# A two-stage fusion layer in fp32: parameters and masks on VectorE, split of the second weight among gating and last products

### What is the reference?

```python
# h: (16, 160, 1024): 128 rows of taps and 32 rows of text for each of 16 channels
dt = exp(log_dt); A = -exp(inv_A_real) + 1j * A_imag; dtA = A * dt
Cc = (B * C) * (exp(dtA) - 1) / A                    # C comes from x
V = exp(dtA[:, :, None] * arange(1024))
K = 2 * einsum('chn,hnl->chl', Cc, V).real            # (16, 128, 1024)
h = concatenate([K, txt], axis=1)
block_mask = mask.reshape(32, 32, 32, 32).sum(axis=(1, 3)) > 0      # blocks of 32 x 32
h = h + layernorm(h) @ (attn_w * repeat(block_mask)).T
y = layernorm(h)
# gate is (8, 16): a row per batch of two channels; A_eff, B_eff: the gated low-rank pair
h = h + y @ ffn_w + bias + (y @ A_eff.T) @ B_eff.T + (y @ A_shared.T) @ B_shared.T
```

### What does the change do?

The two exponentials of the parameters (`exps`, `exps_less_one`) move from GpSimd to VectorE, ahead of and between the first mask sums; GpSimd waits for them and does the raw turns after the last mode parameters. ScalarE centres weight tiles 0 and 1 ahead of the sines. Masks are loaded one tile earlier relative to the weights; the order of mask sums, weight tiles, statistics of tiles 0 and 1 and mode transposes in the head is new, as is the order of tables and factors in tiles 2 to 4. Four of the eight chunks of the second weight (NEARLY = 4) are split in tile T1 - 2 among the gating, behind buffers laid out anew (bl_c in eight pieces, bq_hi and bq_lo elsewhere). d_t becomes two buffers, statistics from tile T1 + 2 on write to `spare`, and statistics and normalizations near the seam come earlier. The loads of the up weight are interleaved with the hops of the following tiles. At the last tile VectorE takes the low parts of two tiles ahead of the residual addition. The core of the diff:

```diff
-        bl_c = [place(f"bl_c{i}", [P, OPB // 2, NLORA, RANK], F32, o) for i, o in enumerate((X0 + 2 * KB, S0))]
-        b_tr = place("b_tr", [P, 2, NQR, P, OPB // 2], F32, S0 + 8 * KB)
-        BQ = (S0, X0 + 2 * KB)
-        bq_hi = [place(f"bq_hi{i}", [P, D], F32R, BQ[i]) for i in range(2)]
-        bq_lo = [place(f"bq_lo{i}", [P, D], F32R, BQ[i] + 4 * KB) for i in range(2)]
+        Q1 = X0 + 38 * KB
+        bl_c = [place(f"bl_c{c}", [P, NLORA, RANK], F32, o + 2 * KB * (c % 2))
+                for c, o in enumerate((X0 + 2 * KB, X0 + 2 * KB, X0 + 6 * KB, X0 + 6 * KB, S0, S0, Q1, Q1))]
+        b_tr = place("b_tr", [P, 2, NQR, P, OPB // 2], F32, S0 + 4 * KB)
+        bq_hi = [place(f"bq_hi{i}", [P, D], F32R, o) for i, o in enumerate((Q1, X0 + 2 * KB))]
+        bq_lo = [place(f"bq_lo{i}", [P, D], F32R, o) for i, o in enumerate((S0, X0 + 6 * KB))]
...
-        d_t = place("d_t", [P, D], F32, X0 + 10 * KB)
-        assert at["end"] <= X0 + 14 * KB
+        assert at["end"] <= X0 + 10 * KB
+
+        d_t = [place(f"d_t{i}", [P, D], F32, o) for i, o in enumerate((X0 + 10 * KB, X0 + 2 * KB))]
+        spare = place("spare", [P, D], F32, X0 + 6 * KB)
...
+        NEARLY = 4
...
+        def low_tiles(g):
+
+            return {T1: (), TILES - 1: (g - 1, g), TILES: ()}.get(g, (g - 1,))
...
+            nat2(T1 + 3)
+            sp.wait_ge(gemm_ok, T1)
+            for i in range(2):
+                sp.wait_ge(up_out[i], 64)
+            sp.wait_ge(bi_out, 32)
+            up_load(0)
+            store_mid(T1 - 1)
+            hop(T1 + 2)
+            up_load(1)
+            nat2(T1 + 4)
+            hop(T1 + 3)
+            up_load(2)
+            hop(T1 + 4)
+            store_out(T1)
+            up_load(3)
+            for g in range(T1 + 2, TILES + 1):
...
-            pool.wait_ge(par_in, 48)
-            exp_parts(G, then, fused, W(1), XW, W(5), W(6), W(7), pint[:, :])
-            fused(W(8), W(7), 1.0, pint[:, :].bitcast(F32), ALU.add, ALU.mult, XW)
+            pool.wait_ge(exp_ok, 1)
...
-            then(G.tensor_scalar(A(9), A(8), dt, -1.0, ALU.mult, ALU.mult))
-            exp_parts(G, then, fused, A(9), N, A(5), A(6), A(7), pint[:, 0:N])
-            tk = pint[:, 0:N].bitcast(F32)
-            then(G.tensor_tensor(A(11), A(7), tk, ALU.mult))
-            fused(A(11), tk, -1.0, A(11), ALU.add, ALU.add)
-
-            pool.wait_ge(k_ev, 1)
-            pool.wait_ge(etab_ok, 1)
-            raw_turns(0)
-
+            pool.wait_ge(expm_ok, 1)
             pool.wait_ge(sin1_ok, 1)
...
+                rest = d_t[0] if t < T1 + 2 else spare
+                if t == T1 - 1:
+                    act.wait_ge(q_in[0], 64)
+                if t == T1 + 2:
+                    act.wait_ge(up_out[1], 64)
+                then(S.activation(rest[:, :], h_t[t % NH][:, :], ACT.Copy, scale=-1.0 / D, accum_out=sc[:, f, 0:1]))
+                then(S.activation(rest[:, :], h_t[t % NH][:, :], ACT.Square, bias=sc[:, f, 0:1], accum_out=sc[:, f, 1:2]))
...
+            center(0)
+            center(1)
             act.wait_ge(turn1_ok, 1)
             S.activation(par[:, 2, 0:N], par[:, 4, 0:N], ACT.Sin, scale=TWO_PI)
             S.activation(par[:, 3, 0:N], par[:, 4, 0:N], ACT.Sin, scale=TWO_PI / 2).then_inc(sin1_ok, 1)
-            center(0)
-            center(1)
             hi_weight(0)
             center(2)
             hi_weight(1)
-            stats(0)
             center(3)
             hi_weight(2)
-            modes_out(0, 4, 0, 1)
+            modes_out(0, 4, 0)
             center(4)
             hi_weight(3)
             hi_tile1(0)
-            stats(1)
+            center(5)
             hi_tile1(1)
-            center(5)
+            center(6)
             hi_weight(4)
-            center(6)
+            center(7)
             hi_weight(5)
-            center(7)
+            modes_out(4, 2, 1)
             hi_weight(6)
             hi_weight(7)
-            modes_out(4, 2, 1, 0)
-            waves(0, second=False)
+            stats(0)
+            stats(1)
+            waves(0)
...
+            def weight_hi(n):
+                j = W2_ORDER[n]
+                if n == 0:
+                    act.wait_ge(w2_in, 64)
+                    act.wait_ge(fd_ev, 2 * KC)
+                    act.wait_ge(bi_out, 32)
+                if n == NEARLY:
+                    act.wait_ge(bg_ps, 2 * NQR)
+                if j == 0:
+                    act.wait_ge(up_out[0], 64)
+                S.activation(w2_hi[:, j, :], w2_raw[:, j, :], ACT.Copy).then_inc(w2_hi_ok, 1)
...
+                    up_hi(0)
+                    up_hi(1)
+                    stats(g)
+                    up_hi(2)
                     normal(T1)
                     up_hi(3)
...
+                        if n < 4 + NEARLY:
+                            weight_hi(n - 4)
...
+                if g == T1 - 2:
+                    stats(T1 - 1)
...
                     hi_tile2(T1)
                     normal(T1 + 1)
-                    act.wait_ge(w2_in, 64)
-                    for n, j in enumerate(W2_ORDER):
-                        act.wait_ge(fd_ev, 2 * KC)
-                        act.wait_ge(bg_ps, 2 * NQR)
-                        act.wait_ge(bi_out, 32)
-                        if j < 2:
-                            act.wait_ge(up_out[0], 64)
-                        S.activation(w2_hi[:, j, :], w2_raw[:, j, :], ACT.Copy).then_inc(w2_hi_ok, 1)
-                    hi_tile2(T1 + 1)
-                    stats(g)
                 if g + 3 >= T1:
                     stats(g + 3)
                 if g == T1 - 1:
-                    normal(g + 3)
+                    for n in range(NEARLY, KC):
+                        weight_hi(n)
+                        if n == KC - 2:
+                            normal(g + 3)
+                    hi_tile2(T1 + 1)
...
+            def exp_parts(src, k, r, p, two_k):
+
+                then(V.tensor_scalar(k, src, 1.0 / math.log(2.0), MAGIC, ALU.mult, ALU.add))
+                then(V.tensor_scalar(k, k, MAGIC, None, ALU.subtract))
+                then(V.scalar_tensor_tensor(r, k, -LN2_HI, src, ALU.mult, ALU.add))
+                then(V.scalar_tensor_tensor(r, k, -LN2_LO, r, ALU.mult, ALU.add))
+                then(V.tensor_scalar(p, r, 1.0 / math.factorial(7), None, ALU.mult))
+                for n in range(6, 0, -1):
+                    then(V.scalar_tensor_tensor(p, p, 1.0 / math.factorial(n), r, ALU.add, ALU.mult))
+                then(V.tensor_scalar(two_k, k, 127.0, 2.0 ** 23, ALU.add, ALU.mult))
+
+            def exps():
+                dve.wait_ge(par_in, 48)
+                exp_parts(W(1), W(5), W(6), W(7), pint[:, :])
+                V.scalar_tensor_tensor(W(8), W(7), 1.0, pint[:, :].bitcast(F32), ALU.add, ALU.mult).then_inc(exp_ok, 1)
+
+            def exps_less_one():
+                dve.wait_ge(exp_ok, 1)
+                then(V.tensor_scalar(A(9), A(8), par[:, 8, N:XW], -1.0, ALU.mult, ALU.mult))
+                exp_parts(A(9), A(5), A(6), A(7), pint[:, 0:N])
+                tk = pint[:, 0:N].bitcast(F32)
+                then(V.tensor_tensor(A(11), A(7), tk, ALU.mult))
+                V.scalar_tensor_tensor(A(11), tk, -1.0, A(11), ALU.add, ALU.add).then_inc(expm_ok, 1)
...
+            exps()
             mask_sums(0)
+            exps_less_one()
             mask_sums(1)
             mask_weight(0)
             mask_sums(2)
@@ -1040,27 +1079,26 @@
             lo_weight(0)
             mask_sums(4)
             mask_weight(3)
-            lo_weight(1)
             dve.wait_ge(den_ok, 1)
             V.reciprocal(A(14), A(14)).then_inc(recip_ok, 1)
+            lo_weight(1)
             mask_sums(5)
             mask_weight(4)
             lo_weight(2)
+            mask_sums(6)
+            mask_weight(5)
             lo_weight(3)
             lo_tile1(0)
-            mask_sums(6)
-            mask_weight(5)
-            lo_tile1(1)
             mask_sums(7)
             mask_weight(6)
+            lo_tile1(1)
+            mask_weight(7)
             lo_weight(4)
-            mask_weight(7)
+            turns(0)
             lo_weight(5)
+            lo_weight(6)
+            lo_weight(7)
             newton(0)
-            lo_weight(6)
-            newton(1)
-            turns(0)
-            lo_weight(7)
             for g in range(8):
                 c_out(g)
             add_rows1(0)
...
+                    newton(g)
                     lo_tile1(g + 1)
                     for n in range(4, 2 * NQR):
                         up_lo(n)
+                        if n < 4 + NEARLY:
+                            weight_lo(n - 4)
...
                     newton(T1 + 1)
                     lo_tile2(T1)
-                    for n, j in enumerate(W2_ORDER):
-                        dve.wait_ge(w2_hi_ok, n + 1)
-                        V.tensor_tensor(w2_lo[:, j, :], w2_raw[:, j, :], w2_hi[:, j, :].bitcast(F32), ALU.subtract)\
-                         .then_inc(w2_lo_ok, 1)
```

(129 more changed lines are left out.)

16 lines of the change are left out of this document (7 added, 9 removed).

### What does the profiler show before the change?

The page is one execution under the profiler, slowest core; times in us unless marked ns, Lnnn a source line. Parts: engine busy times, 40 slices in busy tenths (PEclk is TensorE's granted clock), DMA queues, the critical chain, the costliest instruction groups (busy, mean ns, idle before and its releaser), DMA issues.

```text
span 660.5 us, 8346 instructions
## 1 busy us (share of the span) xinstructions
PE 583.8 (88%) x3182; PEld 500.4 (76%) x3182; DVE 399.4 (60%) x652; ACT 299.5 (45%) x510; POOL 103.3 (16%) x167
## 2 busy tenths in 40 slices
PE   0596997799889899999989966869899999999995
PEld 0585885688778778888855855859788989998994
DVE  4566689699799897634454865324444644654512
ACT  0775336725825733435653945142353443443310
POOL 7882033015114112033100000000000000000000
PEclk9997999989989999999989987979999999999998
DMA  8640113222432535399315752733345344345211
GB/s 324 233 151 0 65 49 110 96 95 96 132 123 97 156 125 161 102 321 329 115 50 109 206 115 65 186 102 96 96 128 138 118 130 138 116 143 144 68 62 64
DMA packets 52661, 85.16 MB, mean 129 GB/s; under 512 B 5147, under 2 KB 38299, under 8 KB 52494
## 3 DMA queue, kind: packets, MB, share of 16 engines
q1 hardware_dynamic: 50414, 80.44, 39.8%
q10 hardware_dynamic: 2208, 4.19, 1.9%
HBM read 42.67 MB, written 31.47 MB: 112 GB/s over the span
## 4 chain that ended last, share of the span: by engine, by line
PE 45%; DVE 18%; ACT 13%; DMA 12%; SPq 6%; issue 3%; POOL 2%; DVEq 0%; ACTq 0%
PE acc L1261 11%; PE acc L1263 10%; PE acc L1262 10%; DMA h_t<-mid_x 7%; SPq L331 6%; ACT d_t L667 4%; PE side L1286 4%; ACT d_t L666 3%; DMA q_t<-d_t 3%; ACT d_t L674 2%; PE tp L1238 2%; DVE dT L931 2%; DMA out_dram<-h_t 1%; PE side L1377 1%; DVE rtmp L1002 1%
## 5 line engine op out<-in xcount | busy, mean ns | idle before, releaser
L1261 PE MATMUL acc<-w_hi,d_hi 128*128 128x512 f32 (+2 forms) x640 | 249.8, 390 | 20.5 <-DVE d_lo L908 7.1
L1263 PE MATMUL acc<-w_hi,d_lo 128*128 128x512 f32 (+2 forms) x640 | 240.3, 375 | 0.0
L1262 PE MATMUL acc<-w_lo,d_hi 128*128 128x512 f32 (+2 forms) x640 | 239.9, 375 | 0.0
L1261 PEld LDWEIGHTS acc<-w_hi,d_hi 128*128 128x128 f32 x640 | 124.2, 194 | 42.2 <-issue 12.9
L1263 PEld LDWEIGHTS acc<-w_hi,d_lo 128*128 128x128 f32 x640 | 123.3, 193 | 21.3
L1262 PEld LDWEIGHTS acc<-w_lo,d_hi 128*128 128x128 f32 x640 | 124.1, 194 | 11.1
L666 ACT ACTIVATE d_t<-h_t 128x1024 f32<-128x1024 f32 x40 | 42.4, 1060 | 109.8 <-DMA h_t<-mid_x 103.4
L931 DVE STREAM_TRANSPOSE dT<-q_t 128x1024 f32<-128x1024 f32 x20 | 45.4, 2272 | 71.2 <-DMA q_t<-d_t 71.2
L714 ACT ACTIVATE kst<-side 128x512 f32<-128x512 f32 x32 | 18.8, 598 | 70.2 <-PE side L1286 70.1
L576 POOL TENSOR_TENSOR ltmp<-c_im,lead 128x1024 f32<-128x1024 f32 x12 | 23.8, 1987 | 166.9 <-DVE left L1026 166.9
L667 ACT ACTIVATE d_t<-h_t,sc 128x1024 f32<-128x1024 f32 x40 | 46.1, 1152 | 1.3
(11 more groups left out here) (183 smaller groups left out, 798.0 us busy)
## 6 DMA issues: line engine op xcount, KB each, us to landing
q_t<-d_t SPq DMA_DIRECT2D x80, 128.0 KB, 3.4
out_dram<-h_t SPq DMA_DIRECT2D x19, 512.0 KB, 2.7
taps<-kst SPq DMA_DIRECT2D x16, 512.0 KB, 3.4
h_t<-taps SPq DMA_DIRECT2D x16, 512.0 KB, 3.4
mid_x<-h_t SPq DMA_DIRECT2D x16, 512.0 KB, 2.8
h_t<-mid_x SPq DMA_DIRECT2D x16, 512.0 KB, 4.0
m_nat<-in_L_attn_mask_dram SPq DMA_DIRECT2D x8, 512.0 KB, 6.7
w_nat<-in_L_attn_weight_dram SPq DMA_DIRECT2D x8, 512.0 KB, 5.4
```

The costliest lines, as they stand in the source:

```text
L1261: mm(dst, l_hi, r_hi, start=start, stop=False)
L1262: mm(dst, l_hi, r_lo, start=False, stop=False)
L1263: return mm(dst, l_lo, r_hi, start=False, stop=stop)
```

### What were the times without the change?

| | before |
|---|---|
| device time, median of 3 (us) | 658.04 (657.05 to 663.14) |
| profiled execution: its own time, span (us) | 662.49, 660.5 |
| TensorE busy (us, share) | 583.8, 88% |
| VectorE busy | 399.4, 60% |
| ScalarE busy | 299.5, 45% |
| GpSimd busy | 103.3, 16% |
| mean granted TensorE clock | 0.965 |

### What was expected?

The kernel was taken as bound by TensorE (584 of 660 us busy). Gains of 4.5 + 2 + 11 + 1 = 18.5 us, less 2.5 us for extra work in the gating, gave 16 us: 642 us, range 633 to 652.

### What happened to the run time?

Change in run time: -3.7%.

| | before | after |
|---|---|---|
| device time, median (us) | 660.12 (657.05 to 663.14, 4 runs) | 636.29 (634.47 to 636.67, 4 runs) |
| ratio of after to before | | 0.9634, 95% interval 0.9577 to 0.9691 |
| profiled execution, span (us) | 660.5 | 634.8 |
| TensorE busy | 583.8 | 574.8 |
| VectorE busy | 399.4 | 405.6 |

The account below looks back on a forecast made before the run.

Parts of the forecast that it names:

- the three places: Where TensorE is made to wait: the head, the seam between the two halves (about 365 to 450 us), the last products.
- every term of the sum but the first: Sum 4.5 + 2 + 11 + 1 us, less 2.5; the first is the head's 4.5 us from an earlier first weight transposition.
- 4.5 + 2 = 6.5 us: Head: 4.5 us from the first weight transposition starting earlier, 2 us from the wait at the last mode transposes.
- 2 us of the 5.3 us wait in front of the last mode transposes: Head: the wait is set by VectorE's queue more than GpSimd's; only 2 us counted, as the queue stays long.
- The estimate of 3 to 4 us for each exponential on VectorE: Head: 3 to 4 us for each of the two, one instruction per step, both ahead of the first masked weight.
- 9 + 2 = 11 us: Seam: 9 of the row transposition's 12 us, by half the split, earlier statistics and two d_t; 2 us at first products.
- 2.5 for the extra work in the gating: Gating: a loss of 2.5 us for VectorE's and ScalarE's extra work inside it, taken off the sum.
- The named wait: Seam: row transposition waits 12.0 us in two pieces of 6 us for VectorE's subtraction; 9 us to be taken back.
- 1 of 3.7 us: Tail: the last low parts go ahead of the residual additions, taking 1 us off 3.7 us.
- The rival of the prediction: Head and gating: exponentials delay VectorE's masks, weight splits stall the last gating products, waits only move: 660 us; within 1%: 0.09.

### Why the time came out where it did, and where the prediction was right and wrong

The change made the kernel 23.8 us faster (660.12 to 636.29 us, ratio 0.9634). The prediction was 642 us with a range of 633 to 652, faster by over 1% with a chance of 0.87; that was a gain of 16 us. The time and the three places were right. The mechanism was right for the first part of the head and wrong for half of the seam, and every term of the sum but the first was mis-sized.

**The main cause is that short instructions no longer stand behind long ones in the queues of VectorE and ScalarE at the seam, where the first product ends and the second begins (14.1 us with the last gated tile), and that the parameters' exponentials left GpSimd in the head (9.2 us). The last tile gave 3.5 us.** These are leads in the two traces: how much earlier VectorE starts the same tile's residual addition. TensorE's instructions are as many as before (3,182 matmuls). With the exponentials alone back on GpSimd the kernel took 644.43 us, 8.1 more; with one residual addition alone behind the second weight's split 640.00 us, 3.7 more.

**Head: predicted 4.5 + 2 = 6.5 us, measured 9.2 in the trace; with the head as before the kernel took 647.47 us, 11.2 us more.** The prediction had the first weight transposition start near 16 instead of 20.49 us, for 4 to 5 us. It started at 15.74 us, and TensorE's first 128x512 product matmul at 34.02 instead of 37.92 us, 3.9 us earlier: this term held. The step that failed is the other one. The prediction counted 2 us of the 5.3 us wait in front of the last mode transposes, as VectorE's queue stays long; the wait vanished wholly, and the rest of the head's 9.2 us is as long as it. In the trace before, TensorE also had the lower clock behind this wait:

```profile
59.00:63.50 4.50, 4.12 (x14) 3.33 (x15) 1.02 (x2) 3.36 (x4) 0.00 (x0) 0.50 0.00 0
```

That the early start alone does not carry the head was shown with only the two exponentials back on GpSimd. The first transposition then started at 12.19 us, the first product at 34.87, and the lead at tile 17 was still only 2.4 us. GpSimd ended its chain of parameters and turns at 48.1 us instead of 35.05, and VectorE waited 5.81 us for it with the last weight tiles behind. So in the new order the exponentials on VectorE are what carries the head. What they would have brought in the old order no run shows. The estimate of 3 to 4 us for each exponential on VectorE held: 3.71 to 6.95 us and 7.99 to 12.0 us.

A fused step of 64 or 65 columns took 0.86 us on GpSimd (two instructions, each waited for) and 0.26 us on VectorE (4.93 to 6.46 us for six). The Trainium skill (GPSIMD Engine Reference, section Engine selection) puts elementwise work on a tile on VectorE and calls GpSimd about 2 times slower for two inputs. In these traces a single two-input instruction is 0.30 against 0.23 us, a ratio of 1.3, and the measurement decides: at this size most of the ratio of a step comes from two waited instructions in place of one.

**Seam: predicted 9 + 2 = 11 us less 2.5 for the extra work in the gating, measured 14.1 from tile 17 to 22.** The named wait, the row transposition's 12.0 us, of which 9 were to go, fell only to 9.8 us: this step failed. More was gained where the prediction had 2 us, at the first products. TensorE's waits there, from tile 18 to 22, before:

```profile
PE acc L1261 <- DVE d_lo L936: 3.9, 1, 3.9
PE acc L1261 <- DVE h_t L1175: 1.8, 1, 1.8
PE acc L1261 <- DVE w_lo L1155: 1.6, 2, 1.4
```

and after:

```profile
PE acc L1317 <- DVE h_t L1231: 1.2, 1, 1.2
PE acc L1317 <- DVE w_lo L1141: 1.0, 1, 1.0
```

They fell from 7.3 to 2.2 us. With the waits went stretches at the lower clock: the seam before has three of them (granted clock 0.66 in 391 to 396 us, 0.60 in 403 to 406, 0.56 in 439 to 443.5), after the change it has one (0.53 in 416 to 419).

The 2.5 us for the split among the gating was mis-sized too: TensorE took 25.2 us for tile 18 with the four chunks in it and without. Nor did the early split carry the gain. With all eight chunks split at the seam TensorE ended the product of tile 20 some 5 us later, but the kernel took 636.90 us, ratio 0.9634 as with four moved, for the wait behind tile 22 shrank from 9.8 to 7.0 us and ended within 0.4 us of its end in the changed kernel.

What set the time is a chain that the prediction did not have. The store of tile 20 frees the buffer for tile 25, and ScalarE has that tile's statistics ahead of the rows of tile 22 for which TensorE waits. The store takes over 10 us, and VectorE starts the last of its additions to tile 22 29 to 30 us after the store's issue, whatever part of the change is undone (times in us):

| undone | store of tile 20 issued | addition of tile 22 | between |
|---|---|---|---|
| nothing | 395.03 | 424.00 | 29.0 |
| the early split of four chunks | 395.56 | 424.60 | 29.0 |
| the early addition of tile 19 | 398.29 | 427.89 | 29.6 |
| the second d_t (and the tail's order) | 399.63 | 429.28 | 29.7 |
| both engines' order at the seam | 401.79 | 431.54 | 29.8 |
| the exponentials on VectorE | 402.01 | 431.99 | 30.0 |
| the whole head | 403.79 | 433.30 | 29.5 |

In the kernel before, with another order in the DMA queue, the store went out at 411.25 us and the addition of tile 22 came at 447.27. No run shortened this chain itself. The parts of the seam are worth about what they move this store:

- the order. With the residual addition of tile 19 alone behind the split 640.00 us, 3.7 more; with all eight chunks split at the seam and statistics and normalization of tile 22 behind the whole split too, 641.62 us, 5.3 more, the hop of that tile (the DMA of its normalized rows) 10 us later.
- the second d_t. With one buffer (and the tail's order as before, 2.1 us in the trace) 643.44 us, 7.2 more; ScalarE waited 5.6 us for a hop, in front of the rest of the split. Here the prediction was right that the buffers belong to the gain, but gave them no size.

These are not parts of a sum: each brings back a wait that the others had uncovered. If they are added all the same (5.3 and, up to tile 38, 4.2 us), some 4 to 5 us of the seam's 14 have no experiment of their own; the interleaved loads of the up weight were not tried alone. Up to 2.9 us of these are the clock in tile 18. TensorE waits 1.85 or 1.86 us there in both traces; behind it the trace before had the lower clock, the trace after did not:

```profile
340.30:346.30 6.00, 5.97 (x11) 2.95 (x12) 3.04 (x5) 0.66 (x2) 0.00 (x0) 0.52 0.37 121
```

```profile
331.00:337.00 6.00, 5.76 (x17) 2.85 (x18) 4.43 (x8) 3.83 (x8) 0.00 (x0) 1.00 0.55 159
```

TensorE took 28.1 us for tile 18 before and 25.2 after. The wait is as long in all eight traced kernels; the tile took 26.7 to 26.8 us with one d_t, with the exponentials on GpSimd and with both engines' order as before, and 25.2 with the head as before, the addition late or the split late. This follows no part of the change, and so these 2.9 us are a matter of the execution that was traced as far as the runs show.

**Tail: predicted 1 of 3.7 us, measured 3.5.** The last tile took 9.8 us behind tile 38 before and 6.2 after. The last low part stood behind the residual addition, and the row transposition waited 1.88 us for it; after it did not wait. In the window that followed the wait, TensorE had the lower clock, before:

```profile
648.00:650.00 2.00, 2.00 (x6) 1.62 (x6) 0.00 (x0) 0.28 (x1) 0.00 (x0) 0.50 0.65 262
650.00:653.00 3.00, 3.00 (x15) 2.50 (x15) 0.00 (x0) 0.00 (x0) 0.00 (x0) 0.81 0.00 0
```

A granted clock of 0.50 is the lower of its two levels, 1.2 of 2.4 GHz. With the old order put back (in the run with one d_t) the last tile took 8.3 us and the clock stayed at 1.00 in these windows, so about 2.1 us are the order's, and the other 1.5 of this execution are the clock's. The prediction gave the clock no term, here or in the seam, and counted only 1 of the waits' 3.7 us: that is how 1 us became 3.5. The Trainium skill (TensorE: Matmul & The Clock Gate, section What's actually happening) names the same two levels, 1.2 GHz for an idle array and 2.4 GHz for a busy one; by the same page's section "Wait — 56ns, not 53.3ns?" a matmul of 512 columns starts every 427 ns in the one and every 216 ns in the other. The trace of the kernel before agrees at the lower level and is a little longer at the higher: behind this wait its 128x512 matmuls started 0.43 us apart (648.49, 648.92, 649.34 us) and then 0.23 us apart (651.33, 651.56, 651.80 us).

**The rival of the prediction**, that the exponentials hold back the masks and the splits stall the gating (660 us), came true in one small part: the first masked weight was 3.7 us later. The splits delayed VectorE's addition of tile 18 by 1.5 us and TensorE not at all.

### What carries over to other kernels?

- A wait at the start of an engine's work need not be the stage's whole price. Ask which chain ends the stage last: here GpSimd's small parameter instructions would have held the head by way of VectorE's queue, and the kernel whose first transposition came earliest (12.19 us) was 8.1 us longer than the one where it came at 15.74.
- Where a bulk job (a weight's split) stands in front of one short instruction that frees a buffer or starts a transfer, move the short instruction first; moving one 1.3 us addition was worth 3.7 us here. Moving half of the bulk away saved some 5 us where it stood and nothing in the end, since the next wait hung on another chain, the store of tile 20. Look for that chain before paying for a saving ahead of it.
- Statistics that need no result tile should not write to the buffer that a transfer is reading: with a scratch of their own they can go ahead of other work, without one they carry the transfer's wait to all behind them.

### What did the runs show of the hardware that had not been expected?

- A 512 KB store whose median is 2.7 us took 10.56 us when the loads of the up weight (four issues) were queued just behind it, and the issues themselves stretched: four issues of such loads took 1.6 us at 363.66 us and 5.0 us at 395.73 us. The same place of the queue was as slow in the other kernels: with both engines' order at the seam as before, the store was issued at 401.79 us and the load that waits for it at 412.39. That the loads behind it are the cause is read from their place in the trace; it was not tried.
- TensorE's clock after a wait of the same length at the same place is not the same in every execution. In the last tile it fell to 0.50 after a wait of 1.88 us in one kernel and stayed at 1.00 in another with the same order. In tile 18, after 1.85 or 1.86 us of waiting, it was 0.52 in the next 6 us in the kernel before and 1.00 in the changed one, which is 2.9 us of TensorE's time for that tile.
